# A row pipeline of convolutions and 8x8 Fourier patches: a new order of its main stage, and v products alternating between two halves of the output rows

## The diff under test

Five things. The multiplication by v moves from VectorE to GpSimd, behind the normalization of each chunk. In GpSimd's loop the band is scaled ahead of the residual. The plans change: final products and sums f1, f2, f3, the inverse transforms (all after v0) and VectorE's window parts (two in q3 and q4, two in v0) get other places. The second and third hidden blocks swap their banks and what they wait for. And the v products of channels c and c + 8 of a block alternate between output partitions 0 to 63 and 64 to 127 of one bank, where before 16 channels went to partitions 0 to 63 of two banks; ScalarE copies them out in four operations of 256 elements a block where there were two of 512.

```diff
--- before.py
+++ after.py
@@ -894,7 +894,7 @@
         n_pool = sem("normed")
         w_pool = sem("norm_weighted")
         b_pool = sem("norm_biased")
-        y_dve = sem("v_multiplied")
+        y_pool = sem("v_multiplied")
         t_mm = sem("pixels_transposed")
         x_act = sem("channels_copied")
         fin_mm = sem("final_products")
@@ -917,12 +917,12 @@
             eng.wait_ge(fin_dve, count + FIN0)
 
         BLOCKS = [f"s{m}" for m in range(NS1)] + [f"q{q}" for q in range(NQK)] + [f"v{r}" for r in range(NV)]
-        PLAN = {"s2": ["t0"], "s4": ["t1"], "s6": ["t2"], "s8": ["t3"], "s10": ["f0"], "s11": ["f1"], "s13": ["f2"],
-                "s15": ["f3"], "v0": ["o0"], "v1": ["o1"], "v2": ["o2"]}
+        PLAN = {"s2": ["t0"], "s4": ["t1"], "s6": ["t2"], "s8": ["t3"], "s10": ["f0"], "s12": ["f1"],
+                "s15": ["f2", "f3"], "v0": ["o0", "o1", "o2"]}
         PLAN_ACT = {"s0": ["c0"], "s2": ["x0"], "s3": ["c1"], "s4": ["x1"], "s5": ["r0"], "s6": ["x2"], "s7": ["r1"],
                     "s8": ["x3"], "q0": ["w0"], "q2": ["w1"], "q3": ["w2"], "q4": ["w3"]}
-        PLAN_DVE = {"s3": ["e0"], "s5": ["e1"], "s11": ["f0"], "s12": ["f1"], "s14": ["f2"],
-                    "q0": ["f3"], "q1": ["y0"], "q2": ["y1"], "v0": ["w0", "w1", "w2", "w3"], "v1": ["a0"],
+        PLAN_DVE = {"s3": ["e0"], "s5": ["e1"], "s11": ["f0"], "s13": ["f1"],
+                    "s15": ["f2", "f3"], "q3": ["w0"], "q4": ["w1"], "v0": ["w2", "w3"], "v1": ["a0"],
                     "v2": ["b0", "a1", "b1"]}
 
         def rows_of_batch(eng, b, row):
@@ -973,7 +973,7 @@
 
         def s1_slot(m):
 
-            return (2, 0, 4)[m % 3]
+            return (2, 4, 0)[m % 3]
 
         def rows_of_image(tensor, b, j, h):
 
@@ -997,7 +997,7 @@
                 nc.gpsimd.memset(raw[0:NF + 1, :, 0:1], 0.0).then_inc(m_set, 1)
                 nc.gpsimd.memset(raw[LO:LO + NF + 1, :, HWID + 1:HWID + 2], 0.0).then_inc(m_set, 1)
                 pool.wait_ge(m_set, NSET)
-                for s in (xa_done, band_z, n_pool, w_pool, b_pool):
+                for s in (xa_done, band_z, n_pool, w_pool, b_pool, y_pool):
                     pool.sem_inc(s, 1)
 
                 def scale_band(k):
@@ -1026,6 +1026,16 @@
                         after(pool, w_pool, NCH * k + c + 1)
                         pool.sem_inc(pool_passed, 1)
                         nc.gpsimd.tensor_tensor(chunk, chunk, across(ln_b), ALU.add).then_inc(b_pool, 1)
+                        after(pool, b_pool, NCH * k + c + 1)
+                        pool.sem_inc(pool_passed, 1)
+                        after(pool, t_mm, NFIN * k)
+                        pool.sem_inc(pool_passed, 1)
+                        pool.wait_ge(v_act, 3 * (k + 1) + 2)
+                        pool.sem_inc(pool_passed, 1)
+                        nc.gpsimd.tensor_tensor(y[:, c * 8:(c + 1) * 8, :].rearrange("p m n -> p (m n)"),
+                                                d[:, c, :, :].rearrange("p i c -> p (i c)"),
+                                                vpix[:, c * CHP:(c + 1) * CHP, :].rearrange("p i c -> p (i c)"),
+                                                ALU.mult).then_inc(y_pool, 1)
 
                 def scale_residual(k):
                     after(pool, xr_in, 32 * (k + 1))
@@ -1041,8 +1051,8 @@
                         scale_band(k0 + j)
                     with pool.Fori(1, NPR - 2) as j:
                         normalize(k0 + j - 1)
+                        scale_band(k0 + j + 2)
                         scale_residual(k0 + j - 1)
-                        scale_band(k0 + j + 2)
                     for j in range(NPR - 2, NPR + 1):
                         normalize(k0 + j - 1)
                         scale_residual(k0 + j - 1)
@@ -1132,9 +1142,9 @@
                 def s1(k, m):
 
                     if m == 1:
+                        after(pe, d_dve, NCH * k)
+                    elif m == 2:
                         pe.wait_ge(v_act, 3 * k + 2)
-                    elif m == 2:
-                        after(pe, d_dve, NCH * k)
                     elif m >= 3:
                         after(pe, s1_dve, 16 * k + m - 2)
                     after(pe, wins_lo, NWP * k + m // (NS1 // 2) * 2 + 2)
@@ -1174,10 +1184,14 @@
                         after(pe, qk_dve, 6 * k + 5 + r)
                     else:
                         pe.wait_ge(v_act, 3 * k + 1 + 2)
-                    for c in range(VB):
-                        ch = r * VB + c
-                        last = split_product(banks[0:PX, r % 2 * 2 + c // 8, c % 8 * PW:(c % 8 + 1) * PW], ch,
-                                             slice(2 * NSPEC, NG), 2 * NF + ch)
+                    for c in range(VB // 2):
+                        for n, (g, h) in enumerate(((0, 1), (0, 0), (1, 0))):
+                            for half in range(2):
+                                ch = r * VB + half * (VB // 2) + c
+                                last = nc.tensor.matmul(
+                                    banks[PX * half:PX * (half + 1), r % 2 * 2, c * PW:(c + 1) * PW],
+                                    G[g][:, ch, 2 * NSPEC:NG], hidden[h][:, 2 * NF + ch, :],
+                                    start=n == 0, stop=n == 2)
                     last.then_inc(v_mm, 1)
 
                 def inverse_dft(k, n):
@@ -1198,7 +1212,7 @@
                         after_final_sums(pe, NFIN * k)
                     else:
                         after(pe, x_act, NFIN * k + f)
-                    after(pe, y_dve, NCH * k + f // 2 + 1)
+                    after(pe, y_pool, NCH * k + f // 2 + 1)
                     for i in range(4):
                         to = banks[0:2 * NF, BT, :].rearrange("p (r s m x) -> p s r m x", r=PS, s=2, m=4)[:, :, :, i, :]
                         last = nc.tensor.transpose(to, y[:, 4 * f + i, :], K["identity"][:, :]
@@ -1285,12 +1299,13 @@
 
                 def copy_v(k, r):
                     after(act, v_mm, 3 * k + r + 1)
-                    after(act, y_dve, NCH * k)
-                    for s in range(2):
-                        last = nc.scalar.activation(by_patch(vpix[PX * s:PX * (s + 1), :, r * VB:(r + 1) * VB]),
-                                                    from_bank(banks[0:PX, r % 2 * 2:r % 2 * 2 + 2, :]
-                                                              .rearrange("p b n -> p (b n)"), s),
-                                                    ACT.Copy, scale=1 / SPEC_SCALE)
+                    after(act, y_pool, NCH * k)
+                    for half in range(2):
+                        c0 = r * VB + half * (VB // 2)
+                        for s in range(2):
+                            last = nc.scalar.activation(by_patch(vpix[PX * s:PX * (s + 1), :, c0:c0 + VB // 2]),
+                                                        from_bank(banks[PX * half:PX * (half + 1), r % 2 * 2, :], s),
+                                                        ACT.Copy, scale=1 / SPEC_SCALE)
                     last.then_inc(v_act, 1)
 
                 def square(k, c):
@@ -1328,7 +1343,7 @@
             @block.vector
             def _(dve):
                 v = nc.vector
-                for s in (wins_lo, s1_dve, qk_dve, u_dve, d_dve, var_dve, y_dve):
+                for s in (wins_lo, s1_dve, qk_dve, u_dve, d_dve, var_dve):
                     dve.sem_inc(s, 1)
                 dve.sem_inc(fin_dve, FIN0)
 
@@ -1342,21 +1357,13 @@
 
                 def centre(k, c):
                     after(dve, u_dve, NCH * k + c + 1)
+                    after(dve, y_pool, NCH * k)
                     v.scalar_tensor_tensor(d[:, c, :, :], u_sum[:, c, :].unsqueeze(2).to_broadcast([128, CHP, NF]),
                                            -1.0 / NF, pixels(c), ALU.mult, ALU.add).then_inc(d_dve, 1)
 
                 def variance(k, c):
                     after(dve, sq_act, NCH * k + c + 1)
                     v.tensor_reduce(var[:, c, :], sq[:, c, :, :], AX, ALU.add).then_inc(var_dve, 1)
-
-                def times_v(k, c):
-                    after(dve, b_pool, NCH * k + c + 1)
-                    after(dve, t_mm, NFIN * k)
-                    dve.wait_ge(v_act, 3 * (k + 1) + 2)
-                    halves = y[:, c * 8:(c + 1) * 8, :].rearrange("p m n -> p (m n)")
-                    v.tensor_tensor(halves, d[:, c, :, :].rearrange("p i c -> p (i c)"),
-                                    vpix[:, c * CHP:(c + 1) * CHP, :].rearrange("p i c -> p (i c)"), ALU.mult
-                                    ).then_inc(y_dve, 1)
 
                 def final(k, f):
                     if f == 0:
@@ -1383,7 +1390,7 @@
 
                 def row(*which):
                     run_row(PLAN_DVE, {"s": hidden_lo, "q": spectral_product, "v": lambda k, r: None},
-                            {"a": channel_sums, "b": centre, "e": variance, "y": times_v, "f": final,
+                            {"a": channel_sums, "b": centre, "e": variance, "f": final,
```

## What the kernel has to compute

```python
x = x + _L0_conv_ref(_gn(x), L0_conv_w)
x = x + _L1_conv_ref(_gn(x), ...)

def fsas(x, hid_w, hid_b, dw_w, dw_b, ln_w, ln_b, out_w, out_b):
    hidden = conv1x1(x, hid_w, hid_b)                      # 48 -> 144 channels
    mid = hidden.shape[1]
    dw = jax.lax.conv_general_dilated(hidden, dw_w[:, None], (1, 1), 'SAME', feature_group_count=mid, ...) + dw_b[None, :, None, None]
    q, k, v = jnp.split(dw, 3, axis=1)
    qf = jnp.fft.rfft2(patch(q))                           # patches of 8 x 8
    kf = jnp.fft.rfft2(patch(k))
    out = jnp.fft.irfft2(qf * kf, s=(PS, PS))
    out = out.transpose(0, 1, 2, 4, 3, 5).reshape(B, C, H, W)
    out = channel_layernorm(out, ln_w, ln_b)
    return conv1x1(v * out, out_w, out_b)
...
return conv1x1(jnp.concatenate([x1, x2], axis=1), last_w, last_b)
```

## Where the time went without the edit

| what | before |
|---|---|
| time, median of 3 | 12155.73 us (12137.32 to 12163.81) |
| profiled execution: its time, its span | 12139.01 us, 12137.1 us |
| mean granted TensorE clock | 0.982 |
| PE busy | 9809.0 us, 81% |
| PE weight loads | 6941.3 us, 57% |
| VectorE (DVE) busy | 9689.1 us, 80% |
| ScalarE (ACT) busy | 6755.8 us, 56% |
| GpSimd (POOL) busy | 5508.5 us, 45% |
| v copies, ScalarE, 64 x 512 | 1536 of 590 ns |
| windows' low parts, VectorE, 113 x 800 | 1024 of 984 ns |
| chain that ended last, largest shares | PE 37%, DVE 21%, issue 11%, ACT 6% |

### One profiled run, no edit

The page is one execution under the profiler, slowest core; times in us unless marked ns, Lnnn a source line. Parts: engine busy times, 40 slices in busy tenths (PEclk is TensorE's granted clock), DMA queues, the critical chain, the costliest instruction groups (busy, mean ns, idle before and its releaser), DMA issues.

```text
span 12137.1 us, 447980 instructions
## 1 busy us (share of the span) xinstructions
PE 9809.0 (81%) x177420; PEld 6941.3 (57%) x177420; DVE 9689.1 (80%) x16014; ACT 6755.8 (56%) x11762; POOL 5508.5 (45%) x4371
## 2 busy tenths in 40 slices
PE   1108999988888888788888887888888878888887
PEld 1105555546666666566666665666666656666665
DVE  7877777768888888688888886888888868888887
ACT  1103333336666666566666665666666656666665
POOL 0000000015565655456565654565565546565655
PEclk9999999989999999899999998999999989999999
DMA  7872333234555555455555554555555445555554
GB/s 298 316 281 72 88 87 87 87 72 84 96 91 95 90 95 92 75 91 93 94 92 95 91 96 70 96 89 96 91 93 94 86 81 91 96 91 96 90 97 83
DMA packets 1561921, 1274.94 MB, mean 105 GB/s; under 512 B 47709, under 2 KB 1474136, under 8 KB 1545304
## 3 DMA queue, kind: packets, MB, share of 16 engines
q1 hardware_dynamic: 1561604, 1271.87, 49.6%
q10 hardware_dynamic: 200, 1.29, 0.0%
HBM read 937.44 MB, written 335.54 MB: 105 GB/s over the span
## 4 chain that ended last, share of the span: by engine, by line
PE 37%; DVE 21%; issue 11%; ACT 6%; POOL 1%; DMA 1%; DVEq 1%; SPq 1%; ACTq 0%; POOLq 0%
PE banks L1155 20%; DVE hidden_lo L1372 6%; PE banks L1190 6%; PE banks L1215 5%; PE banks L1147 5%; ACT hidden_hi L1277 4%; DVE ot L1367 4%; DVE prod L1379 3%; DVE var L1350 2%; DVE u_sum L1341 2%; DVE d L1345 2%; ACT kspec L1283 1%; DVE y L1357 1%; PE banks L1204 1%; DVEq L913 1%
## 5 line engine op out<-in xcount | busy, mean ns | idle before, releaser
L1155 PE MATMUL banks<-hidden_lo,G_hi 101*128 101x64 f16 x36864 | 3542.2, 195 | 583.7 <-DVE hidden_lo L1372 352.6
L1155 PEld LDWEIGHTS banks<-hidden_lo,G_hi 101*128 101x128 f16 x36864 | 3349.8, 103 | 1060.4 <-DVE hidden_lo L1372 559.7
L1155 PE MATMUL banks<-hidden_hi,G_lo 101*128 101x64 f16 x36864 | 3527.8, 194 | 14.4 <-issue 14.4
L1155 PE MATMUL banks<-hidden_hi,G_hi 101*128 101x64 f16 x36864 | 3526.5, 194 | 0.0
L1155 PEld LDWEIGHTS banks<-hidden_hi,G_hi 101*128 101x128 f16 x36864 | 3356.8, 103 | 163.4 <-issue 163.4
L1155 PEld LDWEIGHTS banks<-hidden_hi,G_lo 101*128 101x128 f16 x36864 | 3356.4, 103 | 2.9 <-issue 2.9
L1372 DVE SCALAR_TENSOR_TENSOR hidden_lo<-banks,hidden_hi 100x576 f16<-100x576 f32 x4096 | 3020.0, 753 | 393.6 <-ACT hidden_hi L1277 382.8
L1277 ACT ACTIVATE hidden_hi<-banks 100x576 f16<-100x576 f32 x4096 | 2577.4, 649 | 775.4 <-PE banks L1147 770.5
L1009 POOL TENSOR_SCALAR band<-raw,in_a_cur 113x258 f32<-113x258 f32 x2560 | 2347.0, 940 | 241.6 <-DMA raw<-in_x_dram 123.4
L1147 PE MATMUL banks<-hid_cur_hi,wins_lo 49*128 49x144 f16 x16384 | 1729.0, 229 | 627.5 <-DVE d L1345 278.8
L1033 POOL TENSOR_SCALAR xa<-xa,a_cur,c_cur 128x2048 f32<-128x2048 f32 x256 | 525.2, 2052 | 3541.7 <-DMA xa<-in_x_dram 3541.7
(11 more groups left out here) (202 smaller groups left out, 16891.9 us busy)
## 6 DMA issues: line engine op xcount, KB each, us to landing
xs<-in_x_dram SPq DMA_DIRECT2D x128, 2048.0 KB, 7.4
xa<-in_x_dram SPq DMA_DIRECT2D x512, 512.0 KB, 9.1
out_dram<-ot SPq DMA_DIRECT2D x512, 512.0 KB, 6.0
raw<-in_x_dram SPq DMA_DIRECT2D x496, 481.9 KB, 7.1
mixed<-local_scratch SPq DMA_DIRECT2D x512, 128.0 KB, 8.4
xl<-in_x_dram SPq DMA_DIRECT2D x192, 224.0 KB, 2.8
local_scratch<-y SPq DMA_DIRECT2D x192, 192.0 KB, 2.1
xl<-in_x_dram SPq DMA_DIRECT2D x128, 256.0 KB, 3.0
```

The costliest lines, as they stand in the source:

```text
L1155: last = nc.tensor.matmul(to, G[g][:, ch, columns], hidden[h][:, o, :], start=n == 0, stop=n == 2)
```

## Measured

Faster: a run takes 3.6% less time than it did.

The changed kernel takes 11725.7 us (median of 4 runs, 11720.51 to 11733.66) against 12158.01 us (12137.32 to 12163.81): ratio 0.9642, 95% interval 0.963 to 0.9654, 432 us less. The profiled execution has a span of 11731.8 us at a mean granted clock of 0.970 (before 12137.1 us at 0.982).

What follows compares the result with a forecast made beforehand. In the changed stretch no engine alone was taken as the limit: PE waits for VectorE in the spectral stage and is full in the v stage. 2.7 x 256 = 690 us, less a tenth, near 11530; forecast 11560, range 11330 to 11900.

Steps and rivals of the forecast that it cites:

- the spectral stage saves 1.4 us because the multiplication leaves VectorE: Spectral stage: f3 and both multiplications leave VectorE, two window parts enter; PE takes about 9.2 us for 10.6, 1.4 saved.
- the v stage saves 1.0 us, and ScalarE ends it: v stage: fewer window parts, grouped inverse products, v blocks at 1.0 us; ScalarE's copies end it, about 1.0 us saved.
- The two terms that the step added for VectorE: v stage: two window parts fewer on VectorE, 1.85 us, and inverse products together so that centring waits less, no size given.
- both halves of the output rows work together: v products: the two output halves overlap, as inverse products seemed to, so a v block takes 1.0 us for 1.54.
- The forecast of 11800 us for halves that do not overlap: v products: if the two output halves do not overlap, the kernel takes some 11800 us; no separate chance given.
- the hidden stage saves 0.3 us by moving final sums: Hidden stage: two of four final sums go behind its last part, about 0.3 us saved after a wait at block two.
- a closed loop of GpSimd: GpSimd's window parts, band and residual close a loop longer than the row: 0.5 us more, 12280 us; slower had chance 0.06.
- its largest term: Spectral stage: 1.4 us a row saved, with f3 and both multiplications off VectorE and PE nearly at its own pace.
- The tenth taken off for batch ends: Whole kernel: the summed saving of 690 us over 256 rows was cut by a tenth for batch ends.

## Afterwards

### Why the time fell by 432 us and not by 600

**The main cause.** Most of the gain is the new order of work, not the new v products: with the order alone (the changed kernel with the v products and copies of before) the kernel took 11817.65 us against 12136.6 for the kernel before on the same chip, 319 us less. The products on alternating halves gave the last 92 us, and in the old order nothing at all (12135.95 us). Of the order's gain one swap in GpSimd's loop, the band ahead of the residual, makes 158 us by itself: with that swap alone, the kernel before took 11985.68 us against 12143.9 on its chip. The stages show where each part lies:

| mean of 252 rows, us | hidden stage | spectral stage | v stage | row |
|---|---|---|---|---|
| before | 18.5 | 10.0 | 7.4 | 35.95 |
| before, with the swap alone | 18.5 | 9.5 | 7.4 | 35.35 |
| the whole new order, old v products | 17.8 | 9.5 | 7.4 | 34.67 |
| after | 18.0 | 9.5 | 6.8 | 34.28 |

The swap is the whole saving in the spectral stage, the rest of the order saves in the hidden stage, and the products in the v stage, of which 0.2 us go again in the hidden stage. That rest, some 160 us, came with the plans and the swapped banks. In the new order the final products and sums behind the last hidden block are needed: put back, the kernel took 12204.66 us, 479 us more, of which 1.14 us a row, some 290 us, stand in rows in which the clock did not fall. Two window parts in the spectral stage are needed as well (put back, 12090.9 us, 365 us more), but at most 0.34 us a row of that is their work; the rest is TensorE's lower clock. These two losses are no shares of the 160 us: they were measured in the new order, one at a time, and the clock has its part in both.

**Step: the spectral stage saves 1.4 us because the multiplication leaves VectorE.** Wrong in size and in reason. The step took a row with a stage of 10.60 us, and 36.46 us in all, for the usual one; the stage ran between 9.4 and 12.1 us, mean 10.0 in a mean row of 35.95, and came to 9.5, so 0.6 us. The swap in GpSimd's loop alone, for which the prediction had no term, brings it there. And with the multiplication put back on VectorE in the new order the kernel took 11724.17 us, the same. VectorE had room for it; what had cost time was that it ran beside GpSimd's late normalization: its first half took 2.43 us in one row and 0.99 to 1.08 in the rows beside it, 1294 ns in the mean against 956 once GpSimd's loop was turned round. The Trainium skill, page "SBUF — State Buffer", section "SBUF: two separate sides", says that a VectorE operation with two SBUF inputs and a GpSimd operation that reads SBUF lock one port pair in turn for a whole instruction. The trace agrees: 0.95 us alone, up to 2.47 us beside an operation of 1.83 us.

**Step: the v stage saves 1.0 us, and ScalarE ends it.** The mechanism is right, the size was too large. The stage went from 7.4 to 6.8 us. ScalarE's copies run 3.12 us without a pause until the next row's first hidden parts, and with half of the copies left out the row is shorter by 1.48 us and the kernel takes 11319.43 us. So PE got 2.13 us less work there, and the products shorten the row in which the clock holds by 0.35 us (34.40 to 34.05). The two terms that the step added for VectorE, fewer window parts and less waiting of the centring, show no saving in this stage: with the new order and the old products it still took 7.4 us.

**Step: both halves of the output rows work together.** Right. Alternating, 48 products take 0.78 us, against 1.54 before; the same products to the same places, one half after the other, take about 1.4 us. The Trainium skill, page "TensorEngine Tiling (Array Packing)", section "Key Properties", says that different tiles can run weight loads and matmuls in parallel; the trace of the alternating products agrees, with a pair every 0.032 us. The forecast of 11800 us for halves that do not overlap was too low: with them in sequence the kernel took 12035.64 us, 310 us above the changed kernel, and about 140 of them go with TensorE's lower clock, for which the forecast had no term.

**Step: the hidden stage saves 0.3 us by moving final sums.** Too small: 0.5 us was measured (0.6 with the new order and the old v products), and the old places of those steps cost 1.14 us in the rows of the new order in which the clock held.

**The strongest way to the other side, a closed loop of GpSimd.** It did not happen: GpSimd waits 7.4 to 7.8 us a row for VectorE's window parts, and the window parts wait for its band only at the start of an image.

**The sum.** 0.6 + 0.6 + 0.5, before rounding 1.67 us a row in place of 2.7, times 252 is 421 us. The forecast of 11560 us was low by 166 us, inside its range to 11900; that it lay inside is in part luck, as its largest term had the wrong reason. The tenth taken off for batch ends was too much: 1.67 x 256 is 428 us, and the profiled spans differ by 405, a twentieth less.

**What stays open.** Early in the hidden stage the clock fell in some rows and not in others, with the same 5.26 us of PE work in the v stage ahead. Why the old places of the final sums, 15 to 24 us ahead of the fall, bring it down in four rows of five, and the new places in one of five, was not settled. How the 160 us divide between the final steps, the window parts, the grouped inverse products and the swapped banks was not separated without the clock's share.

### What to carry to other kernels

When an engine gets rid of work, look for the next operation that ends the wait: here PE lost 2.13 us a row, and behind ScalarE's copies, which had grown by 0.36 us a block, 0.35 us of it came through. Before moving work to another engine, read its duration in many rows: if it varies from row to row, its neighbour's order may be the cause, and one swapped line gave 158 us, and with it in place the move gave none. Read a typical row from the mean of many, and watch the granted clock when a change opens a pause for TensorE.

### What the hardware showed that was not expected

The granted clock took back up to a microsecond and more a row on a kernel whose PE is about 80% busy. Behind a pause with 1.10 us of PE work in 3.00 us, the clock stood at 1.2 GHz for 6.80 us; with VectorE's four window parts together, for 13.58 us. Across the kernels, the time per row at 1.2 GHz was 0.78 us before, 1.68 after, 4.47 with the new products alone, 4.20 with the halves in sequence, 6.57 with the old final steps and 8.04 with the old window parts. With that last change the mean row was 1.45 us longer than after, and at least 1.1 us of it came with the clock. In the changed kernel, away from the starts of the images, the falls came at a fixed beat, every fifth row, 34.45 us in place of 34.05. Just ahead of such a fall PE had done 2.20 us of work in 3.40; at the same place of the next row, where the clock held, 2.25:

```profile
core 0: us, PE busy (x) PEld busy (x) DVE busy (x) ACT busy (x) POOL busy (x), PEclk, DMA share, GB/s
5987.70:5991.10 3.40, 2.20 (x45) 1.49 (x41) 3.26 (x5) 3.40 (x7) 3.40 (x4) 1.00 0.00 0
5991.10:5994.50 3.40, 3.40 (x32) 2.60 (x32) 3.39 (x5) 3.25 (x9) 3.22 (x3) 0.50 0.95 153
6022.10:6025.50 3.40, 2.25 (x46) 1.48 (x40) 3.22 (x5) 3.40 (x8) 3.40 (x4) 1.00 0.00 0
```
